# Decoder block on one core: attention by pairs of batches, ternary weights turned by DMA through DRAM, feed-forward in tiles of 128 rows, weights in 1 MB pieces

### What does this kernel compute?

```python
x = x + xattn(_layernorm(x), ctx, wq, wk, wv, wo)   # no mask is applied
x = x + ffn(_layernorm(x), w1, w2)

def xattn(x, c, wq, wk, wv, wo):                    # c: (8, 375, 512), cached keys and values alike
    q = x @ wq.T
    k = concat([c, x @ wk.T], axis=1)               # 487 keys per batch
    v = concat([c, x @ wv.T], axis=1)
    return (softmax(q @ k.T / sqrt(512)) @ v) @ wo.T

def weight_quant(w):                                # ternary weights
    scale = 1.0 / clip(mean(abs(w)), 1e-5)
    return clip(round(w * scale), -1, 1) / scale

def activation_quant(x):                            # per row
    scale = 127.0 / clip(max(abs(x), axis=-1), 1e-5)
    return clip(round(x * scale), -128, 127) / scale

def ffn(x, w1, w2):                                 # w1: (2048, 512), w2: (512, 2048)
    h = gelu(activation_quant(x) @ weight_quant(w1).T)
    return activation_quant(h) @ weight_quant(w2).T
```

### Which lines change?

Attention takes two batches a period, with query, key and value projections over 224 columns. All eight PSUM banks are shared out anew, and loops are unrolled. `w1` and `w2` are loaded in 1 MB pieces, twice (once for the mean, once for the ternary values), by GpSimd's queue. The ternary values are stored to DRAM and come back through a transposing DMA. The result of attention goes through DRAM too and comes back as seven tiles of 128 rows for the feed-forward. `xa1`, the second batch's input, is loaded beside `xa0` before the tail begins.

```diff
+    x2_dram = nc.dram_tensor("x2_dram", [B * L, DM], F32).ap()
+    t1_dram = nc.dram_tensor("t1_dram", [H, DM], BF16).ap()
+    t2_dram = nc.dram_tensor("t2_dram", [DM, H], BF16).ap()
...
-        raw1, raw2 = sb("raw1", [P, HT, DM]), sb("raw2", [P, KD, H])
+        raw = [sb(f"raw{i}", [P, 4 * DM]) for i in range(2)]
...
             def _(sp):
-                load_x1(1, 1)
-                load_kv(1, 1)
-                sp.dma_start(raw1[:, :, :], w1.rearrange("(k p) d -> p k d", p=P)).then_inc(f_loaded[0], 16)
-                sp.dma_start(raw2[:, :, :], w2.rearrange("(k p) h -> p k h", p=P)).then_inc(f_loaded[1], 16)
...
+                for j in (1, 2):
+                    sp.wait_ge(oT_psum, 2 * j)
+                    load_kv(2 * j + 2)
+                    load_kv(2 * j + 3)
+                    store_rows(j - 1)
+                for p in range(2):
+                    sp.wait_ge(t_stored[p], 16 * TURNS // 4)
+                sp.dma_start(w1T[:, :, :], t1_dram, transpose=True).then_inc(w1T_in, 16)
+                store_rows(2)
+                sp.wait_ge(x2_stored, 48)
+                load_tiles(0, EARLY, 0)
+                for p in range(2):
+                    sp.wait_ge(t_stored[p], 16 * TURNS // 2)
+                sp.dma_start(w2T[:, :, :], t2_dram, transpose=True).then_inc(w2T_in, 16)
+                store_rows(3)
...
+            @block.gpsimd
+            def _(pool):
+                for i in range(2 * PIECES):
+                    due(pool, wabs_done, i - 1)
+                    load_piece(i, f1_in)
+                for i in range(2 * PIECES):
+                    if i < 2:
+                        pool.wait_ge(wabs_done, 2 * PIECES - 1 + i)
+                    else:
+                        pool.wait_ge(tern_ready, 2 * (i - 1))
+                    load_piece(i, f2_in)
+                    if i:
+                        store_turn(2 * i - 2)
+                        store_turn(2 * i - 1)
...
             def _(pe):
-                def turn_ternary(t, q, weight):
-                    pe.wait_ge(tern_ready, t + 1)
-                    pe.wait_ge(fturn_ready, t + 1)
-                    dst = wb[:, :].bitcast(BF16)
-                    for c in range(2 * KD):
...
-                        m = nc.tensor.transpose(dst[:, c * P:(c + 1) * P], src, identb[:, :])
-                    m.then_inc(fturn_psum, 1)
...
-                def project(dst, w, src):
+                def project(banks, w, src, done):
                     for m in range(KD):
                         for k in range(KD):
-                            i = nc.tensor.matmul(dst[:, m * L:(m + 1) * L], w[:, k, m * P:(m + 1) * P], src[:, k, :],
-                                                 start=(k == 0), stop=(k == KD - 1))
-                    return i
+                            i = nc.tensor.matmul(banks[m // 2][:, 2 * L * (m % 2):2 * L * (m % 2 + 1)],
+                                                 w[:, k, m * P:(m + 1) * P], both(src, k), start=(k == 0), stop=(k == KD - 1))
+                        if m % 2:
+                            i.then_inc(done, 1)
...
+                    if j == 1:
+                        pe.wait_ge(wabs_done, 2 * PIECES)
+                        for i in range(2):
+                            for c in range(PIECES):
+                                m = nc.tensor.matmul(K[5][:, i:i + 1], ones[:, :], wsum[:, PIECES * i + c:PIECES * i + c + 1],
...
+                for j in range(PAIRS + 1):
+                    period(j, j < PAIRS, j > 0)
+                pe.wait_ge(w1T_in, 16)
+                pe_up(pe, 0)
+                pe_turn_rows(pe, 1)
+                pe_up(pe, 1)
+                pe.wait_ge(w2T_in, 16)
+                pe.wait_ge(x2_ready, B)
...
             def run_ffn(period):
+            for t in range(1, NT + 3):
+                period(t, t % 2, up=2 <= t < NT, middle=1 <= t <= NT, turn=2 <= t < NT + 2, down=t >= 3)
```

More of the change, by code:

```diff
@@ L70, in tail_blocks @@
     w2T = keep("w2T", [P, HT, DM], BF16)
[L71 to L77, removed]
     room = w_in[:, :, :].rearrange("p k n -> p (k n)")
     wv_raw, wo_raw, _, wkn = (room[:, i * KD * DM:(i + 1) * KD * DM].rearrange("p (k d) -> p k d", k=KD)
[L81 removed]
+                              for i in range(4))
     x2 = room[0:L, 0:B * DM].rearrange("p (b d) -> p b d", b=B)
[L84 to L101, removed]
     with ExitStack() as ctx:
@@ new lines, in tail_blocks @@
+        kvT = sb("kvT", [P, KD, S])
+        astats, amv = sb("astats", [L, B, 6]), sb("amv", [L, B, 2])
+        alnv, arstd = sb("alnv", [L, B]), sb("arstd", [L, B])
+        hxT, qT, qkT, zT, oT = (sb(n, [P, KD, 2, L]) for n in ("hxT", "qT", "qkT", "zT", "oT"))
+        mx, nmx, rsum, rinv = (sb(n, [L, 2]) for n in ("mx", "nmx", "rsum", "rinv"))
+        prob = [sb(f"prob{q}", [L, KEYS]) for q in range(2)]
+        probT = [sb(f"probT{q}", [P, KC + 1, L]) for q in range(2)]
+        xt = sb("xt", [P, NT, DM])
@@ new lines, in tail_blocks @@
+        fstats, fmv = sb("fstats", [P, NT, 6]), sb("fmv", [P, NT, 2])
+        flnv, frstd = sb("flnv", [P, NT]), sb("frstd", [P, NT])
+        gl = [r[:, :] for r in raw]
+        hn, y = sb("hn", [P, DM]), [sb(f"fy{p}", [P, DM]) for p in range(2)]
+        amax, qs = sb("amax", [P, 2]), sb("qs", [P, 2])
+        dq1 = [sb(f"dq1{p}", [P, 1]) for p in range(2)]
+        dq2 = [sb(f"dq2{p}", [P, 1]) for p in range(2)]
+        xq, xqT = sb("xq", [P, DM], BF16), sb("xqT", [P, KD, P], BF16)
+        hq = kvT[:, :, :].rearrange("p k s -> p (k s)").bitcast(BF16)[:, 0:H]
@@ new lines, in tail_blocks @@
+        hqT = sb("hqT", [P, HT, P], BF16)
+        consts = sem("consts")
+        wv_psum, wo_psum, wvT_ready, woT_ready = sem("wv_psum"), sem("wo_psum"), sem("wvT_ready"), sem("woT_ready")
+        f1_in, f2_in, t_stored = ([sem(f"{n}{i}") for i in range(2)] for n in ("f1_in", "f2_in", "t_stored"))
+        wabs_done, wsum_psum, winv_step = sem("wabs_done"), sem("wsum_psum"), sem("winv_step")
+        tern_step, tern_ready = sem("tern_step"), sem("tern_ready")
+        w1T_in, w2T_in = sem("w1T_in"), sem("w2T_in")
@@ L167, in tail_blocks @@
         xqT_psum, xqT_ready, h_psum, gelu_ready = sem("xqT_psum"), sem("xqT_ready"), sem("h_psum"), sem("gelu_ready")
-        hqT_psum, hqT_a, y_psum, y_ready = (
-            sem("hqT_psum"), sem("hqT_a"), sem("fy_psum"), sem("fy_ready"))
+        hqT_psum, hqT_a, y_psum, y_ready = sem("hqT_psum"), sem("hqT_a"), sem("fy_psum"), sem("fy_ready")
         y_stored = [sem(f"fy_stored{p}") for p in range(2)]
[L172 to L217, removed]
@@ new lines, in ffn_moments, with ffn_rstd @@
+        def ffn_moments(dve, first, n):
+            dve.wait_ge(xt_in[first > 0], 16)
+            for t in range(first, first + n):
+                nc.vector.bn_stats(fstats[:, t, :], xt[:, t, :]).then_inc(fst_done, 1)
+                dve.wait_ge(fst_done, t + 1)
+                dve.sem_inc(fst_seen, 1)
+                nc.vector.bn_aggr(fmv[:, t, :], fstats[:, t, :]).then_inc(fmv_done, 1)
+        def ffn_rstd(act, first, n, calls):
+            act.wait_ge(fmv_done, first + n)
+            nc.scalar.activation(flnv[:, first:first + n], fmv[:, first:first + n, 1:2].rearrange("p b o -> p (b o)"), ACT.Ln,
+                                 bias=eps[:, :]).then_inc(fln_done, 1)
+            act.wait_ge(fln_done, calls)
+            nc.scalar.activation(frstd[:, first:first + n], flnv[:, first:first + n], ACT.Exp, scale=-0.5).then_inc(frs_ready, 1)
@@ L319, in _ @@
+                load_kv(1)
+                sp.wait_ge(wv_psum, KD)
+                sp.wait_ge(wo_psum, KD)
                 sp.wait_ge(x1_stored, 16 * B)
                 sp.dma_start(x2, x1_dram.rearrange("b t d -> t b d")).then_inc(xr_in, 16)
-                sp.wait_ge(hx_ready, 1)
-                load_x1(2, 0)
-                period(1, 1, 2)
-                with sp.Fori(0, PAIRS - 2) as j:
-                    for i in (2, 3):
-                        period(2 * j + i, i % 2, 2)
-                period(B - 2, 0, 1)
@@ new lines, in _, with ffn_period @@
+                store_rows(2)
[5 more added lines that the diff above has]
+                store_rows(3)
+                sp.wait_ge(x2_stored, 64)
+                load_tiles(EARLY, NT - EARLY, 1)
+                rows = out.rearrange("b t d -> (b t) d")
+                def ffn_period(t, p, up, middle, turn, down):
@@ L374, in period @@
+                def period(j, this, late):
                     if this:
-                        due(act, score_psum, b)
-                        for k in range(KD - 1):
-                            act.wait_ge(kvT_psum, KD * b + k + 1)
-                            nc.scalar.copy(kvT[:, k, :], K[k][:, 0:S]).then_inc(kvT_a, 1)
+                        keep_keys(2 * j, K[0:4])
+                        act.wait_ge(hxT_psum, 2 * j + 2)
+                        due(act, score_psum, 2 * j)
+                        nc.scalar.copy(hxT[:, :, 1, :], four(K[7])).then_inc(hxT_ready, 1)
```

(224 more changed lines are left out.)

643 lines of the change are left out of this document (242 added, 401 removed).

### Where does the old version spend its time?

The page is one execution under the profiler, slowest core; times in us unless marked ns, Lnnn a source line. Parts: engine busy times, 40 slices in busy tenths (PEclk is TensorE's granted clock), DMA queues, the critical chain, the costliest instruction groups (busy, mean ns, idle before and its releaser), DMA issues. The chain is left out here.

```text
span 825.0 us, 13874 instructions
## 1 busy us (share of the span) xinstructions
PE 721.6 (87%) x4812; PEld 611.1 (74%) x4812; DVE 619.4 (75%) x694; ACT 595.9 (72%) x1592; POOL 351.6 (43%) x210
## 2 busy tenths in 40 slices
PE   3888699898998998999986597997999999986995
PEld 3888599698796996987965355885889888754553
DVE  4558699999999999999999996314344454376983
ACT  1549999999999999999999871455333332258782
POOL 0416578688688696886886972000000000000000
PEclk9999899999999999999998689898999999998998
DMA  9730200201102002011026100991111001000101
GB/s 233 277 128 1 90 2 2 103 10 52 62 0 90 23 0 102 11 39 74 0 90 231 45 22 7 301 267 56 49 49 35 18 34 38 1 1 2 33 23 33
DMA packets 18499, 54.31 MB, mean 66 GB/s; under 512 B 2449, under 2 KB 3473, under 8 KB 16914
## 3 DMA queue, kind: packets, MB, share of 16 engines
q1 hardware_dynamic: 18450, 53.72, 19.6%
HBM read 48.32 MB, written 5.39 MB: 65 GB/s over the span
## 5 line engine op out<-in xcount | busy, mean ns | idle before, releaser
L1015 POOL TENSOR_TENSOR h<-h,bc 128x896 f32<-128x896 f32 x126 | 263.4, 2091 | 129.9 <-DVE h L1457 71.6
L1146 ACT ACTIVATE dA<-dt,a_neg 128x111 f32<-128x111 f32 x1024 | 292.5, 376 | 9.0 <-DVE h L1457 7.9
L1457 DVE TENSOR_TENSOR_SCAN h<-dA,u 128x896 f32<-128x896 f32 x128 | 257.2, 2010 | 11.7 <-ACT dA L1146 11.7
L1283 PE MATMUL yb<-h,ident 128*128 128x224 f32 x736 | 167.1, 375 | 28.9 <-POOL h L1019 13.4
L1283 PEld LDWEIGHTS yb<-h,ident 128*128 128x128 f32 x736 | 142.2, 202 | 46.9 <-issue 15.6
L1440 DVE TENSOR_TENSOR u<-u,bc 128x896 f32<-128x896 f32 x128 | 140.5, 1098 | 4.9 <-DVE u L1427 1.3
L1217 PE MATMUL pre<-hT,w_in 128*128 (+1 forms) x960 | 112.2, 277 | 3.3 <-DMA w_in<-in_L_attn_W_in_dram 3.0
L1217 PEld LDWEIGHTS pre<-hT,w_in 128*128 128x128 f32 x960 | 111.9, 194 | 3.7 <-issue 3.1
L1019 POOL TENSOR_TENSOR h<-h 128x448 f32<-128x448 f32 x70 | 79.3, 1133 | 5.5
L1294 PE MATMUL pre<-w_out,ym 128*112 128x512 f32 x128 | 58.3, 597 | 8.1 <-ACT z L1108 7.2
L1234 PE MATMUL pre<-hid,diag 128*128 128x112 f32 x512 | 59.8, 276 | 3.0 <-ACT hid L1057 3.0
(11 more groups left out here) (186 smaller groups left out, 964.2 us busy)
## 6 DMA issues: line engine op xcount, KB each, us to landing
bc<-bc_dram SPq DMA_DIRECT2D x8, 1792.0 KB, 6.6
raw<-in_L_ffn_w_dram SPq DMA_DIRECT2D x2, 4096.0 KB, 29.5
w_in<-in_L_attn_W_in_dram SPq DMA_DIRECT2D x8, 512.0 KB, 6.8
hT<-in_ctx_dram SPq DMA_DIRECT2D x4, 750.0 KB
kv<-in_ctx_dram SPq DMA_DIRECT2D x4, 750.0 KB
w_out<-in_L_attn_W_out_dram SPq DMA_DIRECT2D x1, 2048.0 KB, 13.7
x_dram<-x SPq DMA_DIRECT2D x8, 224.0 KB, 2.3
xa<-x_dram SPq DMA_DIRECT2D x8, 224.0 KB, 7.9
```

What stands on the lines that cost most here:

```text
L1015: i = nc.gpsimd.tensor_tensor(states, states, of_states(bc[p], 1, k), ALU.mult)
L1146: i = nc.scalar.activation(dA[:, k % RA, (c * NU + n) * L + 1:(c * NU + n + 1) * L], dt[p][:, ct, 1:L], ACT.Exp, scale=a_neg[:, ct, state: ...
L1283: i = nc.tensor.matmul(yb[g % 2][:, 0:NC * L].rearrange("p (c t) -> p c t", c=NC), ident[:, :], h[:, k % RH, :, n, :], start=False, skip_g ...
L1457: nc.vector.tensor_tensor_scan(states, dA[:, k % RA, :], u[:, k % RU, 0:NC * NU * L], 0.0, ALU.mult, ALU.add).then_inc(scan_done, 1)
```

### How long did it take before?

| | us |
|---|---|
| median of 3 runs | 830.17 (827.96 to 830.5) |
| the profiled execution's own time | 826.82 |
| its span in the profile | 825.0 |
| PE busy | 721.6 (87%) |
| PEld busy | 611.1 (74%) |
| DVE busy | 619.4 (75%) |
| ACT busy | 595.9 (72%) |
| POOL busy | 351.6 (43%) |

### What did the forecast say?

TensorE was taken to bound the changed stretch; about 38 us of savings less 11 us of new stalls gave 27 us, and 830 - 27 is 803 us, range 784 to 824.

### Faster or slower?

The edit cost 0.9% of the run time.

| | before | after |
|---|---|---|
| median, us | 827.96 (827.43 to 830.5, 5 runs) | 835.51 (833.76 to 836.5, 5 runs) |
| span in the profile, us | 825.0 | 834.6 |
| PE busy, us | 721.6 | 703.7 |
| DVE busy, us | 619.4 | 610.9 |
| ACT busy, us | 595.9 | 556.2 |

The ratio is 1.009 (95% interval 1.0073 to 1.0106): the kernel became 0.9% slower, though each of its engines but GpSimd works less. TensorE has 17.9 us less to do and ends 9.6 us later, so it must stand idle for some 27 us more. The stretches say where. These are of the kernel after; the columns are those of the earlier trace rows.

A forecast was written before the change was run, and what follows sets the result against it.

The forecast's parts named there:

- TensorE bounds attention: In 600:620 TensorE is busy all 20 us, so attention shortens by what leaves TensorE, less the new stalls.
- Pairing: Attention projections: 376 ns for 224 columns against 452 ns for two of 112, saving about 15 us over 192 pairs.
- TensorE's turning of ternary pieces: Turning the ternary feed-forward weights leaves TensorE, saving 9.8 us.
- One of eight feed-forward periods: Feed-forward: a period of 128 rows should cost the same as before, so dropping one of eight saves 9 us.
- TensorE's gap near 560 us: TensorE's 5 us of idle time near 560 us mostly goes.
- New stalls of 11 us: New TensorE waits in attention: perhaps 7 us for all eight sums, another 4 or so in the first and last periods.
- 7 for the last sum: Period 1: TensorE waits for all eight sums, the last 1 MB piece requested only after the sixth; perhaps 7 us.
- 4 as a guess: First and last attention periods have less of another batch to fill their waits: another 4 us or so.
- a slow transposing DMA of the ternary weights: Turn of w2 before the feed-forward: could take 90 us, start the feed-forward 55 us late, end at 858 us; slower 0.09.

The follow-up runs named there:

- the reordered kernel: The changed kernel with sums of |w| spread out, statistics of batches 2 to 7 moved later, and the end of attention reordered: 803.27 us, ratio 0.9699.

### Why was the prediction wrong?

It forecast 803 us, range 784 to 824, clearly faster; the kernel took 835.5 us, 0.9% slower than before. The main cause is waits of TensorE that come from the new order of work in the engines' programs, 32.2 us in all: with the same work in another order the kernel took 803.3 us against 835.5. The largest is the wait for the mean of the feed-forward weights, which needs the sums of `|w|` over eight 1 MB pieces, made on ScalarE. The last piece could be asked for only when the sixth sum freed its buffer, and the last three sums stood next to each other late in the second pair's period. TensorE waited 17.0 us there. With the fourth to eighth sums spread out over the first two periods, and nothing else changed, the kernel took 816.6 us, 18.9 less.

Point by point:

- **TensorE bounds attention, so what leaves it is gained.** This held where the stretch is full. It does not hold where TensorE waits, and the prediction took the fullness of the old schedule for a property of the stretch. Between 600 and 620 us TensorE's busy time fell from 20.0 to 10.5 us.
- **Pairing (one matmul over 224 columns for two over 112) saves 76 ns on each of 192 pairs, 15 us.** Right in mechanism and nearly in size: with projections over 112 columns again, in the reordered kernel, the time rose from 803.3 to 816.4 us, 13.1 us.
- **TensorE's turning of ternary pieces, 9.8 us, goes.** It went: no such group is left in the profile after. What came in its place is small: the ternary pieces on VectorE once wait 4.7 us for a store to DRAM, and TensorE waits 4.2 us behind them. No run took this part back alone.
- **One of eight feed-forward periods goes, 9 us.** Right in mechanism: two periods take 17.6 us after as before (down-projections start at 775.54, 793.15 and 810.77 us), and there are seven. From the last output projection to the end it was 825.0 - 733.8 = 91.2 us before and 834.6 - 750.9 = 83.7 us after, 7.5 us less and not 8.8. The rows of tiles 5 and 6 now go through DRAM, and their statistics stood ahead of tile 2: TensorE waited 8.4 us there, where the longest such wait before was 6.9 us. No run took the tiles of 128 rows back alone.
- **TensorE's gap near 560 us (5 us) mostly goes.** Failed. A longer one came at 543.9 us: ScalarE and VectorE held the copies of batch 1's keys back for statistics of batches not needed until later, which wait for a load. TensorE waited 10.4 us. With those statistics and the third sum behind the copies the kernel took 829.1 us, 6.4 less.
- **New stalls of 11 us: 7 for the last sum, 4 as a guess.** This is the step that failed, and it is most of the miss: these waits were worth 32.2 us and not 11. The place of the first was right: the prediction named the wait for all eight sums. Its size was taken as one piece's share of a 4 MB load, 7 us. In fact the wait held the end of the sixth sum, a load of 11.55 us, the eighth sum of 2 us, and the start of matmuls again. It also cost more than itself, since the output projection behind it took 9.97 us where it takes 6.87 at full clock. Taken out, it gave 18.9 us. The guess of 4 us for the rest stood for waits that were worth 13.7 us: 6.4 for the statistics above, and 7.3 for the end of attention, where the kernel took 828.2 us once tile 0 was turned behind the last output projection and the statistics of tiles 5 and 6 came in the third period of the feed-forward. The prediction did not follow these through each engine's program.
- **If the kernel gets slower, it is by a slow transposing DMA of the ternary weights.** Wrong in its mechanism, though the kernel did end slower. Each transpose of 2 MB landed 15 us after its issue, 59 and 40 us ahead of its first reader, and with each made twice the kernel took 836.2 us, the same. So the chance of 0.09 for slower stood on a cause that played no part.

The prediction's number for a kernel with these gains and 11 us of stalls was 803, and the reordered kernel measured 803.3. That is partly luck. The wait for the eighth sum, put at 7 us, is gone from it altogether, so other terms were too good: TensorE still waits 4.5 us for keys and values near where the old gap was, 3.5 us for VectorE behind a store to DRAM, and pairing gives 1.9 us less than forecast. What makes up the rest was not tried.

The Trainium skill, page "PSUM — Partial Sum Buffer", section "Engine vs sequencer instructions", says that the queues of ScalarE, VectorE and GpSimd are strictly first in, first out. The trace agrees: ScalarE had the key copies' input from 543.9 us and did nothing from 540.3 to 549.2, behind an instruction that waited. By that rule the new program shows beforehand which instructions stand behind which wait; how long each wait lasts has to be estimated.

### What carries over to other kernels?

When a change moves work between engines or cuts a load into pieces, write down for each engine, in program order, what every instruction waits for, and give each wait for a transfer its whole loop: the instruction that frees the buffer, the request, the landing, the instruction that reads it. A sum or a statistic that is needed late must not stand ahead of a copy that TensorE needs now. And take a saving on the busiest engine at full value only where that engine stays busy in the new order; after an idle stretch the matmuls behind it can be slower as well (here 9.97 us against 6.87).

### What did the runs show of the hardware?

- **The clock after an idle stretch.** After TensorE's idle stretch from 592.5 to 609.5 us, the mean granted clock of 600:620 was 0.53 of full speed, near the lower of its two levels (1.2 of 2.4 GHz), and the output projection took 9.97 us; after continuous work the clock was 1.00 and the same 16 records took 6.87 us. With the sums spread out and the idle stretch gone, 580:600 and 600:620 showed 1.00 and that projection took 6.96 us. The lower clock thus cost 3.1 us on top of a wait of 17.0. The Trainium skill, page "TensorE: Matmul & The Clock Gate", section "What's actually happening", names the same two levels. The trace agrees: of the 64 records of the output projections the shortest takes 0.59 us and the longest 1.17 us, twice as long.
- **Columns of a float32 matmul.** With 128 x 128 weights and the clock at 1.00, 16 matmuls over 112 columns took 3.61 us, 226 ns each, and over 224 columns 6.07 us, 379 ns each: twice the columns for 1.68 times the time.
- **Transposing DMA from DRAM.** 2 MB of bfloat16 took 15.0 and 14.9 us from issue to landing, about 140 GB/s (2.1 MB / 15 us). With each made twice, w1's two took 17.9 and 14.3 us and w2's two 14.9 and 9.5 us, the last at 221 GB/s. Of w2's, the first had a 1280 KB load issued 0.5 us ahead of it, the second had no other load beside it:

```profile
L286 SPq DMA_TRANSPOSE w2T<-t_dram x1: 11330/11330/11330, 720.6 to 720.6; - x1
L288 SPq DMA_TRANSPOSE w2T<-t_dram x1: 7494/7494/7494, 735.5 to 735.5; - x1
...
DMA to landing us min/median/max: 9.5/12.2/14.9
```

The first line of it is the first issue, the second the repeated one, with the time that SyncE's queue was held (11.3 and 7.5 us); the last is the landing. Whether that load is all of the difference was not tried. The Trainium skill, page "DMA: Bandwidth & Descriptors", section "Latency and other measured facts", gives 261 GB/s for a transposing DMA of one kernel; all of these here are slower, and for this kernel the measured 15 us counts.
